# Rearranging the filler products, the ternary weight steps and their buffers around 128 attention units

## The chip, the cores and the metric

The kernel runs on one Trainium2 chip, on all eight cores. Each core computes one of the eight batch items and no core talks to another. The time is the device time in microseconds (us) of the slowest core.

## The reference, cut to what matters

```python
xn = layernorm(x)                                    # x: (8, 2048, 2048)
q = rope(xn @ Wq); k = rope(xn @ Wk); v = xn @ Wv    # 8 query heads, 2 key/value heads, 256 wide
scores = where(causal, q @ k.T / 16, -1e9)
out = softmax(scores) @ v
qp = q[..., :3] . dirs[h]; kp = k[..., :3] . dirs[h]
geo = where(causal, qp[:, None] * kp[None, :], -1e9)
geo_out = softmax(geo) @ v
out = out + head_scale[h] * (geo_out - out)
attn = out @ Wo
thr = 0.7 * mean(|W|, axis=-1)
ternary = where(W > thr, 1, where(W < -thr, -1, 0))  # W: (2048, 2048)
result = x + attn + (xn @ ternary.T + bias)
```

## The kernel before, in words

Three stages follow one another. Stage one normalizes and turns x into `xnT`, which stays in SBUF, and makes the values, the keys and three quarters of head 0's queries. Stage two, some 230 to 1009 us on the core shown, is a loop over 128 units in slots `s`, one unit per slot: head `h`, row block `qt` of 128 rows (0 to 15), with `g = qt // 4` and `j = qt % 4`. A unit is `w = 128 * (qt + 1)` columns wide, so the units of a head grow from 128 to 2048 columns. Stage three multiplies the attention output by Wo and adds the ternary result, which waits in DRAM (`y_dram`).

In slot `s`:

- TensorE (PE) makes the scores of unit `s` (L720, L721, mask L723), then a part of the product of probabilities and values of a finished group of four units (`weigh`, L738), then one filler product of 16 matmuls of 128x512 (L640): `Q`, half of a 512-column block of the next queries, or `F`, the ternary product of output block `o` (16 blocks) and token block `tb` (4). `main_job(s)` says which. Sometimes a tiny `QP` product follows (L665).
- VectorE (DVE) adds bias and the residual x to the F product of the slot before (`f_copy`, L912), finds the row maximum of unit `s` from PSUM (L962), makes the diagonal block of the geometric term (L938), scales and adds the two exponentials of unit `s - 1` (L975, L976, L978), and then does extra work: a rotation of a query block (`rope`, L831 to L836) where `rope_at(s)` says so, and one quarter of a ternary step (`ternary(o, k)`, L853 for even k, L855 for odd k) where `tern_step(s)` says so.
- ScalarE (ACT) makes the geometric exponential (L1065, L1067), copies a Q product (`pair_copy`, L1009), makes the exponential of the scores (L1077), copies finished attention blocks (`out_copy`, L1053) and where `tern_step` gives k = -1 sums |W| of a weight block (`row_sum`, L1017), for which the block's 1 MB must have landed.
- SyncE's queue (SP) turns the probabilities of unit `s - 2` by a transposing DMA (`turn_p`, L468), turns a finished ternary block into `qf` (`turn_tern`, L445) where `tern_turn(s)` says so, and loads residual x for the next F (`load_xT`, L437), which first waits until the store that used that buffer has landed.
- GpSimd's queue (POOL) stores F results (L548) and attention blocks (L565) and loads query weights (L529), ternary weights (`tern_load`, L536) and output weights (L540).

The scores share four PSUM banks. Units with g = 0 take one bank, with g = 1 two, with g = 2 three and with g = 3 all four, so from `qt` = 8 on a unit's scores can only start when the exponential of the unit before has been made. The products share four other banks in the order of the list `JOBS`.

Per head h < 7 the fillers stand so: slots 0 and 1 Q of this head; 2 and 3, 4 and 5 the four F of block 2h; 6 and 7 Q; 8 and 9 F of block 2h+1; 10 and 11 Q; 12 and 13 F; 14 and 15 Q. Head 7 has F in slots 2 to 5 and 7 to 10, and no filler in 6 and 11 to 15. The ternary quarters stand in slots 2 to 5 and 9 to 12, `row_sum` in slots 1 and 8, `turn_tern` in slots 6 and 14, `rope` in slots 0, 2, 8 and 12. Weight halves are loaded in slots 6 and 7 and in 13 and 14. There is one `qf`, and three buffers `xy` for residual x and F results; x is loaded in the slot of the F before.

Of the kernel before, what the change touches and what calls it, by code (L numbers as in the profile page):

```python
# [24 lines left out]
def host_constants():  # L25
# [20 lines left out]
    d["maskG"] = m.astype(np.float32)  # L46
# [54 lines left out]
def main_job(s):  # L101


    if s >= NU:
        return None
    h, qt, g, j = unit(s)
    if qt < 2:
        return ("Q", h, 3, qt)
    if h == H - 1:
        k = qt - 2 if qt < 6 else qt - 3 if 7 <= qt < 11 else None  # L110
    elif g == 0:
        k = j - 2
    elif j < 2:
        k = 2 * g + j
    else:
        return ("Q", h + 1, g - 1, j - 2)
    return None if k is None else ("F", 2 * h + k // 4, k % 4)


def rope_at(s):  # L120

    if s >= NU:
        return None
    h, qt, g, j = unit(s)
    if qt == 2:
        return (h, 3)
    if j == 0 and g >= 2 and h < H - 1:
        return (h + 1, g - 2)
    if qt == 0 and h >= 1:
        return (h, 2)  # L130
    return None
# [8 lines left out]
def tern_step(s):  # L140

    if s >= NU:
        return None
    h, qt, _, _ = unit(s)
    if 1 <= qt <= 5:
        return 2 * h + 1, qt - 2
    if 8 <= qt <= 12 and h < H - 1:
        return 2 * h + 2, qt - 9
    return None


def tern_load(s):
# [4 lines left out]
    return {6: (2 * h + 2, 0), 7: (2 * h + 2, 1), 13: (2 * h + 3, 0), 14: (2 * h + 3, 1)}.get(qt)  # L157


def tern_turn(s):  # L160
# [4 lines left out]
    return 2 * h + 1 if qt == 6 else 2 * h + 2 if qt == 14 and h < H - 1 else None  # L165
# [35 lines left out]
F_NO = {key: k for k, key in enumerate(F_LIST)}  # L201
QP_NO = {key: k for k, key in enumerate(key for key, _ in JOBS if key[0] == "QP")}
# [31 lines left out]
def build_program():  # L234
# [19 lines left out]
    inp("maskG", [128, 128], F32)  # L254
# [5 lines left out]
    with ExitStack() as ctx:  # L260
# [35 lines left out]
        qf = new("qf", C, BF16)  # L296
# [7 lines left out]
        xy = [new(f"xy{k}", 512, F32) for k in range(3)]  # L304
# [3 lines left out]
        ltn = new("ltn", 1024, BF16)  # L308
# [3 lines left out]
        maskG = new("maskG_sb", 128, F32)  # L312
# [10 lines left out]
        cm = new("cm", 2 * NT * H, F32)  # L323
# [45 lines left out]
        d_qf = sem("d_qf")  # L369
        d_x = [sem(f"d_x{k}") for k in range(3)]  # L370
        d_y = [sem(f"d_y{k}") for k in range(3)]
# [43 lines left out]
        def _(sp):  # L415
            for dst, src in ((ident, "ident"), (dirs, "dirs"), (maskS, "maskS"), (maskG, "maskG"),
# [16 lines left out]
            def load_xT(k):  # L433
                _, o, tb = F_LIST[k]
                if k >= 3:
                    sp.wait_ge(d_y[k % 3], 16 * (k // 3))
                sp.dma_start(out=xy[k % 3][:],  # L437
                             in_=ap["XT"][o * 128:(o + 1) * 128, tb * 512:(tb + 1) * 512]
                             ).then_inc(d_x[k % 3], 16)

            def turn_tern(o):
                sp.wait_ge(v_q, 5 * o + 5)
                if o >= 1:
                    sp.wait_ge(p_job, JOB[("F", o - 1, 3)] + 1)
                sp.dma_start(out=qf[:].rearrange("p (c n) -> p c n", n=128), in_=tern[:],  # L445
                             transpose=True).then_inc(d_qf, 16)
# [3 lines left out]
            load_xT(0)  # L450
# [21 lines left out]
            for s in range(NU + 2):  # L472
# [18 lines left out]
                key = main_job(s)  # L491
                if key and key[0] == "F" and F_NO[key] + 1 < len(F_LIST):
                    load_xT(F_NO[key] + 1)

            sp.wait_ge(p_job, JOB[F_LIST[-1]] + 1)
            for h in range(H):
# [4 lines left out]
            for k in range(3):  # L501
                sp.wait_ge(d_y[k], 16 * len([f for f in range(len(F_LIST)) if f % 3 == k]))
# [15 lines left out]
        def _(gp):  # L518
# [26 lines left out]
            def store_y(k):  # L545
# [3 lines left out]
                             in_=xy[k % 3][:]).then_inc(d_y[k % 3], 16)  # L549
# [49 lines left out]
        def _(pe):  # L599
# [53 lines left out]
            def f_part(key, c0, c1):  # L653
                _, o, tb = key
                by_block(key, lambda c: qf[:, c * 128:(c + 1) * 128], c0, c1,
                         lambda: pe.wait_ge(d_qf, 16 * (o + 1)))
# [11 lines left out]
            pe.wait_ge(d_const, 16 * 6)  # L668
# [124 lines left out]
        def _(ve):  # L793
            ve.wait_ge(d_const, 16 * 6)
# [326 lines left out]
```

## Time and profile before

| | |
|---|---|
| median of two runs | 1252.98 us (1252.23 to 1253.72) |
| profiled execution, its own time | 1261.98 us |
| its span, slowest core (core 6) | 1260.4 us |
| spans of the eight cores | 1232.2 to 1260.4 us |
| mean granted TensorE clock, core 6 | 0.940 |
| TensorE matmul busy | 1098.0 us (87%) |
| VectorE busy | 755.6 us (60%) |
| ScalarE busy | 525.2 us (42%) |

All times in the rows are on core 6, counted from the start of its span. In a timeline row the first number is the start, the second the duration, and brackets at the end hold the idle time of that engine just before and what ended it. "x" stands ahead of a count.

### The profile page before, as it was taken

The page shows a single profiled execution, that of the slowest core. Times are in us where ns is not written, and L with a number is a line of the kernel's source. Part 1 is how long each engine was busy: PE and PEld are TensorE (multiplying, and loading weights), DVE is VectorE, ACT ScalarE, POOL GpSimd, SP SyncE. Part 2 cuts the span into 40 slices and gives each one's busy share as a digit, 9 for nine tenths or more (in the row PEclk, how much of TensorE's full clock was granted, in tenths as well). Part 3 has the DMA queues.
Part 4 walks back from the last instruction along what each step waited for, and adds up shares of the span by engine and source line. Part 5 has one row for each costly group of instructions (what it writes and reads, how often), then busy time and mean ns, then how long its engine had stood idle before and what let it go on. Part 6 is the DMA issues. An engine that isn't in the chain of part 4 may idle for free.

```text
span 1260.4 us, 18526 instructions; the slowest of 8 cores (1232.2 to 1260.4 us)
## 1 busy us (share of the span) xinstructions
PE 1098.0 (87%) x5416; PEld 512.4 (41%) x5416; DVE 755.6 (60%) x1685; ACT 525.2 (42%) x982; POOL 165.6 (13%) x285
## 2 busy tenths in 40 slices
PE   0779779888989998998998899898897669999997
PEld 0334334434444443443443444444443224444443
DVE  3544545688778778778778778877875611211211
ACT  2323422466556656556656656556554510000000
POOL 2000000111111110120120120121111002211111
PEclk9889889899998998999998999998997689999999
DMA  9934203495984994994898898995888388995452
GB/s 206 243 88 156 80 9 91 86 192 132 170 186 95 197 193 94 187 191 116 178 177 150 177 179 156 179 189 119 165 137 156 72 233 236 215 280 170 134 165 86
DMA packets 254371, 197.50 MB, mean 157 GB/s; under 512 B 185016, under 2 KB 213816, under 8 KB 252224
## 3 DMA queue, kind: packets, MB, share of 16 engines
q1 hardware_dynamic: 206752, 116.57, 43.2%
q0 software_dynamic: 47520, 79.74, 27.7%
q8 instruction: 46, 0.75, 0.3%
q14 instruction: 53, 0.43, 0.1%
HBM read 131.22 MB, written 41.98 MB: 137 GB/s over the span
## 4 chain that ended last, share of the span: by engine, by line
PE 71%; DVE 10%; issue 8%; DMA 6%; ACT 3%; SPq 1%; another core or an unknown queue 0%; DVEq 0%; ACTq 0%; POOL 0%; POOLq 0%
PE ps_t L640 14%; PE ps_j L640 12%; PE ps_s L761 9%; PE ps_t L738 5%; PE ps_s L720 5%; PE ps_s L721 5%; PE ps_j L761 4%; PE ps_t L761 4%; PE ps_s L640 4%; DVE nmx L962 3%; PE ps_j L738 3%; PE ps_s L626 3%; DMA pt<-es 2%; PE ps_t L614 1%; DMA wf<-WF 1%
## 5 line engine op out<-in xcount | busy, mean ns | idle before, releaser
L1077 ACT ACTIVATE es<-ps_s,nmx 128x128 bf16<-128x128 f32 (+15 forms) x128 | 149.2, 1165 | 200.8 <-DVE nmx L962 190.8
L962 DVE TENSOR_REDUCE nmx<-ps_s 128x1 f32<-128x128 f32 (+15 forms) x128 | 164.9, 1288 | 81.7 <-PE ps_s L723 81.7
L1065 ACT ACTIVATE eg<-kpb,nmg,qp 128x128 bf16<-128x128 bf16 (+14 forms) x120 | 148.7, 1239 | 79.3 <-DVE es L978 79.3
L720 PE MATMUL ps_s<-kT,qT 128*128 128x512 bf16 (+2 forms) x320 | 122.0, 381 | 61.5 <-ACT es L1077 59.5
L640 PE MATMUL ps_t<-xnT,qf 128*128 128x512 bf16 x512 | 118.0, 384 | 8.1 <-DMA qf<-tern 8.1
L721 PE MATMUL ps_s<-kT,qT 128*128 128x512 bf16 (+2 forms) x320 | 120.0, 387 | 0.0
L640 PE MATMUL ps_j<-xnT,qf 128*128 128x512 bf16 x512 | 115.7, 379 | 0.2 <-DMA qf<-tern 0.2
L640 PE MATMUL ps_t<-xnT,wq 128*128 128x512 bf16 x480 | 110.4, 384 | 0.0
L640 PE MATMUL ps_j<-xnT,wq 128*128 128x512 bf16 x480 | 110.1, 383 | 0.0
L978 DVE TENSOR_TENSOR es<-es,eg 128x128 bf16<-128x128 bf16 (+15 forms) x128 | 92.8, 725 | 13.7 <-DVE es L976 0.5
L989 DVE TENSOR_TENSOR yb<-ps_s,yb 128x512 f32<-128x512 f32 x32 | 20.2, 684 | 119.4 <-PE ps_s L761 115.0
L565 POOL DMA_DIRECT2D ao_dram<-ao x64 | 35.6, 556 | 419.7 <-ACT ao L1053 397.2
L640 PEld LDWEIGHTS ps_t<-xnT,qf 128*128 128x128 bf16 x512 | 50.2, 99 | 68.5 <-issue 11.5
L720 PEld LDWEIGHTS ps_s<-kT,qT 128*128 128x128 bf16 x320 | 33.0, 103 | 107.3 <-issue 79.2
L975 DVE TENSOR_SCALAR eg<-eg,sums 128x128 bf16<-128x128 bf16 (+15 forms) x128 | 64.7, 505 | 14.4 <-DVE sums L971 1.0
L614 PE MATMUL ps_t<-ident_sb,xn 128*128 128x128 bf16 x256 | 21.7, 252 | 57.3 <-ACT xnT L999 33.2
L640 PEld LDWEIGHTS ps_j<-xnT,qf 128*128 128x128 bf16 x512 | 48.9, 98 | 55.1 <-issue 0.9
L640 PEld LDWEIGHTS ps_j<-xnT,wq 128*128 128x128 bf16 x480 | 47.0, 99 | 55.7 <-issue 4.5
L640 PEld LDWEIGHTS ps_t<-xnT,wq 128*128 128x128 bf16 x480 | 46.8, 99 | 54.9 <-issue 3.4
L548 POOL DMA_DIRECT2D y_dram<-xy x64 | 35.2, 550 | 245.5 <-DVE xy L912 235.7
L738 PE MATMUL ps_t<-pt,vt 128*128 128x512 bf16 x248 | 55.4, 368 | 10.2 <-DMA pt<-es 10.0
L976 DVE TENSOR_SCALAR es<-es,sums 128x128 bf16<-128x128 bf16 (+15 forms) x128 | 64.0, 500 | 0.0
(161 smaller groups left out, 1651.4 us busy)
## 6 DMA issues: line engine op xcount, KB each, us to landing
xt<-X SPq DMA_DIRECT2D x16, 1024.0 KB, 9.6
wf<-WF POOLq DMA_DIRECT2D x32, 512.0 KB, 6.6
xy<-XT SPq DMA_DIRECT2D x64, 256.0 KB, 5.5
y_dram<-xy POOLq DMA_DIRECT2D x64, 256.0 KB, 4.5
yb<-y_dram SPq DMA_DIRECT2D x64, 256.0 KB, 6.8
OUTT<-yb POOLq DMA_DIRECT2D x64, 256.0 KB, 3.8
cs<-CS SPq DMA_DIRECT2D x36, 256.0 KB, 4.3
wq<-WQ POOLq DMA_DIRECT2D x32, 256.0 KB, 7.7
```

Source lines behind the costliest of these rows:

```text
L626: m = pe.matmul(o, xnT[:, lo:lo + 128], wv[:, c * 512:(c + 1) * 512], start=c == 0, stop=c == NCH - 1)
L640: m = pe.matmul(o, weight(c), xnT[:, x:x + 512], start=c == 0, stop=c == NCH - 1)
L720: pe.matmul(o, q0, kT[:, k0:k0 + w], start=True, stop=False)
L721: m = pe.matmul(o, q1, kT[:, k0 + T:k0 + T + w], start=False, stop=kt < g)
L738: m = pe.matmul(o[:, q0:512], vt[:, v0:v0 + 128], p[:, kc * 512 + q0:(kc + 1) * 512], start=kc == 0, stop=kc == last)
L761: m = pe.matmul(obank(4 * o + tb), wo[o // 4][c // 8][:, (c % 8) * 512 + (o % 4) * 128:(c % 8) * 512 + (o % 4) * 128 + 128], aoT[:, c * T ...
L962: ve.reduce_max(nmx[s % 2][:], ps_s[:, b0:b0 + (s % NT + 1) * 128], AX.X, negate=True).then_inc(v_mx, 1)
L975: ve.tensor_scalar(g_[:, 0:kl], g_[:, 0:kl], sm[:, 7:8], None, ALU.mult).then_inc(v_sc, 1)
L976: ve.tensor_scalar(e[:, 0:kl], e[:, 0:kl], sm[:, 6:7], None, ALU.mult).then_inc(v_sc, 1)
L978: ve.tensor_tensor(e[:, 0:kl], e[:, 0:kl], g_[:, 0:kl], ALU.add).then_inc(v_pc, 1)
L1065: ac.activation(e[:, 0:kl - 128], kpb[h % 2][:, 0:kl - 128], AF.Exp, bias=nmg[:, s:s + 1], scale=qp[:, s:s + 1], accum_out=sm[:, 2:3])
L1077: ac.activation(es[s % 3][:, 0:kl], ps_s[:, b0:b0 + kl], AF.Exp, bias=nmx[s % 2][:], accum_out=sm[:, 0:1]).then_inc(a_es, 1)
```

## The change

- `main_job`: per head h < 7, Q of this head in slots 0 and 1, the four F of block 2h in 2 to 5, the six Q of the next head in 6 to 11, the four F of block 2h+1 in 12 to 15. Head 7: F in 2 to 5 and 12 to 15, nothing in 6 to 11.
- `rope`: slots 0, 2, 8 and 10 instead of 0, 2, 8 and 12.
- `ternary`: block 2h+1 in slots 0 (quarter 0), 1 (quarters 1 and 2) and 3 (quarter 3); block 2h+2 in slots 7 (0 and 1) and 9 (2 and 3). `row_sum` in slots 6 and 15, that of block 1 ahead of the loop. Weight halves loaded in slots 4 and 5 and in 13 and 14. `turn_tern` in slots 4 and 10, into one of two `qf`.
- Four `xy` buffers; x is loaded three slots ahead of its product.
- The scaling takes both per-row factors in one instruction, so the small multiply ahead of it (L971) goes.
- `maskG` and `ltn` go (to make room); `maskS` serves both, `tern` is written in place, `cm` is held in bf16.
- The loads of stage three wait for the F product of their own token block.

```diff
 def main_job(s):
...
     if qt < 2:
         return ("Q", h, 3, qt)
-    if h == H - 1:
-        k = qt - 2 if qt < 6 else qt - 3 if 7 <= qt < 11 else None
-    elif g == 0:
-        k = j - 2
-    elif j < 2:
-        k = 2 * g + j
-    else:
-        return ("Q", h + 1, g - 1, j - 2)
-    return None if k is None else ("F", 2 * h + k // 4, k % 4)
+    if qt < 6:
+        return ("F", 2 * h, qt - 2)
+    if qt >= 12:
+        return "F", 2 * h + 1, qt - 12
+    return ("Q", h + 1, (qt - 6) // 2, qt % 2) if h < H - 1 else None
...
-    if j == 0 and g >= 2 and h < H - 1:
-        return (h + 1, g - 2)
+    if qt in (8, 10) and h < H - 1:
+        return (h + 1, (qt - 8) // 2)
...
-def tern_step(s):
+def tern_steps(s):
...
-    if 1 <= qt <= 5:
-        return 2 * h + 1, qt - 2
-    if 8 <= qt <= 12 and h < H - 1:
-        return 2 * h + 2, qt - 9
-    return None
+    odd = {0: [0], 1: [1, 2], 3: [3]}
+    even = {7: [0, 1], 9: [2, 3]}
+    if qt in odd:
+        return 2 * h + 1, odd[qt]
+    return (2 * h + 2, even[qt]) if qt in even and h < H - 1 else None
+
+def tern_sum(s):
...
+    return {6: 2 * h + 2, 15: 2 * h + 3}.get(qt)
...
-    return {6: (2 * h + 2, 0), 7: (2 * h + 2, 1), 13: (2 * h + 3, 0), 14: (2 * h + 3, 1)}.get(qt)
+    return {4: (2 * h + 2, 0), 5: (2 * h + 2, 1), 13: (2 * h + 3, 0), 14: (2 * h + 3, 1)}.get(qt)
...
-    return 2 * h + 1 if qt == 6 else 2 * h + 2 if qt == 14 and h < H - 1 else None
+    return 2 * h + 1 if qt == 4 else 2 * h + 2 if qt == 10 and h < H - 1 else None
...
+F_SLOT = [s for s in range(NU) if main_job(s) and main_job(s)[0] == "F"]
+NX = 4
+X_AHEAD = 3
...
             def load_xT(k):
                 _, o, tb = F_LIST[k]
-                if k >= 3:
-                    sp.wait_ge(d_y[k % 3], 16 * (k // 3))
+                if k >= NX:
+                    sp.wait_ge(d_y[k % NX], 16 * (k // NX))
...
             def turn_tern(o):
                 sp.wait_ge(v_q, 5 * o + 5)
-                if o >= 1:
-                    sp.wait_ge(p_job, JOB[("F", o - 1, 3)] + 1)
+                if o >= 2:
+                    sp.wait_ge(p_job, JOB[("F", o - 2, 3)] + 1)
...
-                key = main_job(s)
-                if key and key[0] == "F" and F_NO[key] + 1 < len(F_LIST):
-                    load_xT(F_NO[key] + 1)
-
-            sp.wait_ge(p_job, JOB[F_LIST[-1]] + 1)
+                if s + X_AHEAD in F_SLOT:
+                    load_xT(F_SLOT.index(s + X_AHEAD))
             for h in range(H):
+                sp.wait_ge(p_job, JOB[("F", NT - 1, h // 2)] + 1)
...
                 if join:
-                    ve.wait_ge(v_sm, 3 * u + 2)
-                    ve.tensor_tensor(sm[:, 6:8], sm[:, 4:6], hs2[:, 2 * h:2 * h + 2], ALU.mult
-                                     ).then_inc(v_sm, 1)
-                if join:
-                    ve.wait_ge(v_sm, 3 * u + 3)
-                    ve.tensor_scalar(g_[:, 0:kl], g_[:, 0:kl], sm[:, 7:8], None, ALU.mult).then_inc(v_sc, 1)
-                    ve.tensor_scalar(e[:, 0:kl], e[:, 0:kl], sm[:, 6:7], None, ALU.mult).then_inc(v_sc, 1)
+                    ve.wait_ge(v_sm, 2 * u + 2)
+                    ve.tensor_scalar(g_[:, 0:kl], g_[:, 0:kl], sm[:, 5:6], hs2[:, 2 * h + 1:2 * h + 2],
+                                     ALU.mult, ALU.mult).then_inc(v_sc, 1)
+                    ve.tensor_scalar(e[:, 0:kl], e[:, 0:kl], sm[:, 4:5], hs2[:, 2 * h:2 * h + 1],
+                                     ALU.mult, ALU.mult).then_inc(v_sc, 1)
...
+            row_sum(1)
...
```

## Rows read from the trace of the kernel before

**Rows 1.** Chain in order of time: filler of slot 0, heads 1 and 7

```profile
323.32 3.45 PE ps_t L640 x16
...
909.23 3.45 PE ps_t L640 x16
```

**Rows 2.** Who waited for whom: us in total, times, longest us

```profile
PE ps_s L720 <- ACT es L1077: 59.5, 25, 5.0
...
ACT tern L1017 <- DMA wf<-WF: 29.3, 7, 5.6
```

**Rows 3.** Timeline, PE, head 3: first scores of slots 9, 10, 11, 13, 14, 15, 0

```profile
564.48 0.38 PE L720 MATMUL ps_s<-kT,qT 128*128 128x512 bf16 x1
...
572.17 0.38 PE L720 MATMUL ps_s<-kT,qT 128*128 128x512 bf16 x1 [2.69 <-ACT es L1077]
...
579.41 0.38 PE L720 MATMUL ps_s<-kT,qT 128*128 128x512 bf16 x1
...
590.55 0.38 PE L720 MATMUL ps_s<-kT,qT 128*128 128x512 bf16 x1
...
599.30 0.38 PE L720 MATMUL ps_s<-kT,qT 128*128 128x512 bf16 x1 [2.95 <-ACT es L1077]
...
607.41 0.38 PE L720 MATMUL ps_s<-kT,qT 128*128 128x512 bf16 x1
...
614.16 0.22 PE L720 MATMUL ps_s<-kT,qT 128*128 128x128 bf16 x1 [0.38 <-ACT es L1077]
```

**Rows 4.** Timeline, DVE, head 3: rope and ternary of slot 12, maximum of slot 13

```profile
591.02 0.68 DVE L831 TENSOR_TENSOR qT<-raw,cs 128x1024 bf16<-128x1024 bf16 x1
...
593.28 1.28 DVE L855 SCALAR_TENSOR_TENSOR tern<-wf,thr,ltn 128x1024 bf16<-128x1024 f32 x1
...
595.21 2.02 DVE L962 TENSOR_REDUCE nmx<-ps_s 128x1 f32<-128x1792 f32 x1
```

**Rows 5.** Timeline, ACT, head 3: row_sum of slot 8

```profile
567.00 1.91 ACT L1017 ACTIVATE tern<-wf 128x2048 bf16<-128x2048 f32 x1 [3.32 <-DMA wf<-WF]
```

**Rows 6.** Timeline, POOL, head 3: stores of slots 5 and 7, weight half

```profile
548.93 0.54 POOL L565 DMA_DIRECT2D ao_dram<-ao  x1 [1.89 <-ACT ao L1053]
...
560.34 0.54 POOL L536 DMA_DIRECT2D wf<-WF  x1
```

**Rows 7.** Groups by line and shape, DVE: both kinds of ternary quarter

```profile
L855 DVE SCALAR_TENSOR_TENSOR tern<-wf,thr,ltn 128x1024 bf16<-128x1024 f32 x32 | 40.9, 1277 | 0.0
...
L853 DVE TENSOR_SCALAR ltn<-wf,thr 128x1024 bf16<-128x1024 f32 x32 | 24.0, 750 | 1.7
```

**Rows 8.** Timeline, SP queue: turn_tern of slots 6 and 14; head 7, slot 5

```profile
550.69 3.62 SPq L445 DMA_TRANSPOSE qf<-tern  x1
...
602.19 8.22 SPq L445 DMA_TRANSPOSE qf<-tern  x1
...
932.73 1.46 SPq L468 DMA_TRANSPOSE ptb<-es  x1
```

**Rows 9.** Timeline, DVE and PE, head 3: unit 3's sum, slot 6's value product

```profile
542.65 0.42 DVE L978 TENSOR_TENSOR es<-es,eg 128x512 bf16<-128x512 bf16 x1
...
551.25 0.54 PE L738 MATMUL ps_t<-ptb,vt 128*128 128x512 bf16 x2
```

**Rows 10.** Timeline, PE, head 7: first scores and waits, slots 6, 7, 13, 15

```profile
939.67 0.38 PE L720 MATMUL ps_s<-kT,qT 128*128 128x512 bf16 x1
...
943.50 0.54 PE L738 MATMUL ps_j<-ptb,vt 128*128 128x512 bf16 x2 [2.85 <-DMA ptb<-es]
...
953.64 5.86 PE L640 MATMUL ps_t<-xnT,qf 128*128 128x512 bf16 x16 [8.11 <-DMA qf<-tern]
...
986.89 0.58 PE L720 MATMUL ps_s<-kT,qT 128*128 128x512 bf16 x1 [2.27 <-ACT es L1077]
...
1002.27 0.38 PE L720 MATMUL ps_s<-kT,qT 128*128 128x512 bf16 x1 [2.42 <-ACT es L1077]
```

**Rows 11.** SP queue's waits, 905 to 1010 us

```profile
SPq L436 <- DMA y_dram<-xy: 5.8, 1, 5.8
```

## What I expect, worked out before the run

> **What bounds the kernel now.** TensorE is the busiest engine by far (87% of the span, in the table above) and leads the page's chain, so the question is where TensorE stands still inside the loop and which of those stops the change touches. The chain in order of time gives the length of a head: from head 1 to head 7 the filler of slot 0 starts every (909.23 - 323.32) / 6 = 97.65 us [rows 1]. The table of waits names the stop: first scores waiting for the exponential of the unit before, 59.5 us in 25 times, and beside it ScalarE's row_sum waiting for weights, 29.3 us in 7 times [rows 2]. The timeline of TensorE shows where: in head 3 one stop at slot 10 (2.69 us) and one at slot 14 (2.95 us) [rows 3]. Both come back in heads 0 to 6. Each has its own cause. At slot 14 VectorE is late: rope, a ternary quarter and f_copy stand in front of the maximum of slot 13, which starts at 595.21 although its scores began at 590.55 [rows 3, 4]. At slot 10 ScalarE is late: row_sum stood 3.32 us waiting for the second weight half [rows 5]. Head 7 is a case of its own: 2.85 and 8.11 us of waiting for turned tiles, then five units without filler [rows 10], all because SP waited for a store of y before it could turn the block [rows 11].
>
> **Slot 14's stop goes.** From the scores of slot 13 to those of slot 15 it is 16.86 us [rows 3]. What would it be with VectorE free? Slot 15 shows the loop of scores, maximum, exponential and next scores alone: 614.16 - 607.41 = 6.75 us [rows 3]. A unit of 128 columns less needs about 0.35 us less (two matmuls of 128 columns 3.45 / 32 = 0.11 [rows 1], the maximum 2.02 / 14 = 0.14 [rows 4], the exponential about 0.1). So slots 13 and 14 would take 6.05 + 6.40 = 12.45 us. The change leaves only f_copy in slots 12 to 15, and that fits in while the scores are made. Gain 16.86 - 12.45 = 4.4 us a head, times 7 heads: **31 us**. It holds more than the stop itself because the matmuls after it run at the slow clock for a while. With none of that it is the 2.95 us alone, less 0.6 us by which the bare loop exceeds the products: 16 us is the low end.
>
> **Slot 10's stop becomes one at slot 8, and smaller.** Slots 9 and 10 took 579.41 - 564.48 = 14.93 us [rows 3]. Without the stop they are product bound; I count 4.86 and 5.56 us (scores of 10 and 11 blocks at 0.11, value parts 0.2 and 0.86, filler 3.45), so 4.5 us too much in head 3, and the wait of ScalarE there was 3.32 where the mean of the seven is 29.3 / 7 = 4.19 [rows 2, 5]: 5.3 us a head. In the new order the second half is issued behind slot 5's store, which ended at 549.5 [rows 6], and lands as long after as the old one did (567.0 - 560.34 = 6.7 us [rows 5, 6]), at 556.2. Then come row_sum with its read-out (2.1 us) and, at row_sum's pace of 1.91 us for 2048 columns [rows 5] and a fixed part, the geometric exponential of slot 7 (1.5 in two pieces), pair_copy (0.5) and the exponential (1.3): 561.6. TensorE wants the scores of slot 8 two products behind its value part of slot 6, 551.25 [rows 9] + 0.4 + 3.45 + 0.9 + 0.2 + 3.45 = 559.6: a stop of 2 us, which with the mean's extra 0.9 us and part of a slow clock I price at 3. Gain 2.3 us a head: **16 us**. Bounds 0 (the loads now meet the query weights of slots 2 and 3 and land late) and 5.3 us a head (they land before they are wanted), 0 to 37.
>
> **VectorE's load moves into slots 7 to 10, where units are already wide.** rope costs 593.28 - 591.02 = 2.26 us [rows 4], two quarters 0.75 + 1.28 = 2.0 [rows 7]. The two f_copies of those slots (0.7 each) leave, and each unit saves some 0.3 us because the small multiply and its wait are gone. Slot by slot, from the start of one maximum: slot 8 needs 3.3 + 2.26, slot 9 3.5 + 2.0 and 0.6 for QP's copies, slot 10 3.7 + 2.26, against 4.86, 5.56 and 5.45 us of TensorE. The maximum of slot 9 starts 0.5 us late, that of 10 1.3, that of 11 0.9. TensorE has about half a microsecond to spare in each, so it stops 0.3, 0.8 and 0.8 us: 1.9 us a head, **-13 us**. Bounds 0 and -31: that is slot 14's 4.4 us, the row that shows such a queue in front of a maximum. In narrow slots 0, 1 and 3 VectorE falls up to 2 us behind, which costs nothing since units 0 to 3 have a bank each and only wait for the exponential of slot 15.
>
> **SP's queue.** turn_tern moves from slot 6 to slot 4, ahead of turn_p of unit 3, which slot 6 needs; the one of slot 14 moves to 10, with three slots to recover. The turn holds the queue 3.62 us in quiet and 8.22 us beside weight loads [rows 8]. Unit 3 was ready at 543.1 and TensorE wanted it at 551.25 [rows 9]. Quarter 3 stands one unit ahead of that, so I place the turn's start near 537.5 and unit 3, with less in front of it, at 542: the queue is free at 541 to 546, in time. I take 0 in heads 1 to 6, and 5 us for head 0 (no value products before slot 6, so less time) and head 7 together: **-5 us**. Upper bound in the rivals. x three slots ahead with four buffers: the f_copy never waited long for x, so nothing in heads 0 to 6. row_sum in slot 15 and the one ahead of the loop stand beside idle ScalarE: 0. Two homes and the waits of the last loads: 0, since SP reaches those behind the last turn_p in any case.
>
> DMA: Bandwidth & Descriptors in the Trainium skill, section "Queues, rings and completion order", says that a completion increment is written only after every earlier write of the same DMA engine, also those of other queues. By it unit 3's small transfer could not report before the turned block and the weight half ahead of it, so it speaks against slot 4. By that rule the term would be that of the second rival instead of -5. The trace agrees with the rule: in head 7 unit 3's turn, issued at 932.73, released TensorE only at 943.50 [rows 8, 10].
>
> **Head 7.** From the scores of slot 6 to those of slot 15 it is 1002.27 - 939.67 = 62.6 us [rows 10]. After: slots 6 and 7 without filler some 3.3 us each (VectorE's work in them); slots 13 and 14 without filler took 1002.27 - 986.89 = 15.4 us, so 7.5 and 7.9, and 0.45 less for each 128 columns at the slow clock gives 5.2, 5.65, 6.1 and 6.55 for slots 8 to 11, sum 23.5. Slots 12 to 14 with filler 5.8 + 6.05 + 6.4, and 2.4 for one filler at the slow clock (5.86 against 3.45 [rows 1, 10]). Together 50.8: gain 11.8, and 1.5 more in slot 15 and behind it (scores at full clock, 0.7 back for f_copy): **13 us**. Bounds 5 and 17.
>
> **Sum.** 31 + 16 - 13 - 5 + 13 = 42 us off the profiled execution's 1261.98 us. The median of the runs shown is 9 us lower, but the stops are those of every head, so the same 42 us would give 1211. Four terms have their likely error on one side (weights landing late, the queue on VectorE), so I take 37: **1216 us**.
>
> **Rivals.** *Half the gain is eaten*: the weights in slot 5 land as late as they did in slot 7 (term 0) and VectorE's queue in slots 9 to 11 costs 3 us a head (-21). 31 + 0 - 21 - 5 + 13 = 18: 1235 us. For it: slots 2 to 6 already carry query weights, the next kpb row and the stores, and row_sum waited in all seven heads [rows 2]. Against: no x loads and only small turns there.
>
> *The turned block delays unit 3 in every head* (slower side). If SP's queue is held 8.22 us [rows 8] from 537.5 on, unit 3's turn is issued at 545.7; with the 10.8 us of head 7 (943.50 - 932.73 [rows 8, 10]) it lands at 556.5, 5.3 us behind the want, and with a slow clock of some 2 us behind it that is 7.3 us in 8 heads, 58 us in place of 5: 42 - 53 = -11, so 1264 us. It beats the gain once the stop at slot 6 with its slow clock passes 42 / 8 + 0.6 = 5.9 us a head.
>
> *Two per-row factors make the scaling slower.* No row shows a scaling with two factors read per row. Nearest are L853, two operations with one such factor, 750 ns for 1024 fp32 columns, and L855, 1277 ns [rows 7]. If two factors dropped it to one column a nanosecond, 17408 columns a head in two instructions would cost some 27 us more, VectorE would need about 100 us a head and bound the loop: some 1285 us. L853 shows that a second operation is free, so I take no cost. VectorE: DVE Perf Modes, section "Mode 4×_2P — both tricks at once", in the Trainium skill has the second operation in pipeline slices of its own, which would make it free too.
>
> **How the numbers follow.** The forecast (1216, its own range 1200 to 1228) 0.58; half the gain 0.27; unit 3 late 0.07; slow scaling 0.03; 0.05 for a larger gain, with the weights in time (below 1198). The range reaches from 1198 to 1241. A measurement of this kernel can tell 2% from no change, 25 us; below 1228 lies nearly all of the forecast and the larger gain, and little of the second case: faster 0.64, same 0.28, slower 0.08.
>
> **What would show it.** Right: no stop of the first scores at slot 14, one at slot 8 of about 2 us following row_sum's wait, three of less than 1 us at slots 10 to 12, head 7 without a wait for qf, a head of about 92.5 us. Wrong: TensorE waiting for ptb at slot 6 beyond heads 0 and 7; stops over 2 us at slots 10 to 12; L975 and L976 longer than before at the same width.

## The result and the profile after

The changed kernel is slower: the ratio of its time to that of the kernel before, both on the same chip, is 1.024, with a 95% interval of 1.020 to 1.029. Its median was 1298.98 us over 11 runs, some of them in a state in which one die is slowed whatever the kernel; before had 1258.93 us there, and ratios here and below leave disturbed runs out. The forecast was 1216 us. The profiled execution took 1288.76 us, its slowest core 1287.2 us against 1260.4 us before.

Names and slots stay; line numbers move by a few: the products' line is 642, first scores 722, second 723, weighing 740, the exponential 1081, turn_tern 447, turn_p 471, row_sum 1019, the scaling 974 and 976.

The page of the changed kernel (slowest core, core 2): its chain by engine and by line, and the group of the value products, whose last column is idle time and who ended it. `ptb` holds the turned probabilities of the even groups of units (g 0 and 2), `pt` those of the odd ones, and `es` the probabilities before the turn:

```profile
PE 49%; DVE 16%; DMA 15%; issue 13%; SPq 3%; ACT 2%; DVEq 1%; POOL 0%; another core or an unknown queue 0%; ACTq 0%; POOLq 0%
DMA ptb<-es 9%; PE ps_s L763 9%; PE ps_j L642 9%; PE ps_t L642 5%; PE ps_t L763 4%; PE ps_j L763 4%; DVE nmx L964 4%; PE ps_s L642 4%; PE ps_s L628 3%; PE ps_s L722 3%; PE ps_s L723 3%; DMA wv<-WV 2%; PE ps_t L740 2%; SPq L447 2%; DMA pt<-es 2%
...
L740 PE MATMUL ps_t<-ptb,vt 128*128 128x512 bf16 (+3 forms) x125 | 29.8, 361 | 64.0 <-DMA ptb<-es 62.3
```

The transfer of turned tiles that the value product (`weigh`) reads, ptb, is now 9% of the chain; DMA as a whole had 6% before. The waits of the same core (us in total, times, longest) are those of [rows 2] for the changed kernel:

```profile
PE ps_t L740 <- DMA ptb<-es: 62.3, 7, 12.8
...
PE ps_s L722 <- ACT es L1081: 31.7, 38, 3.1
...
PE ps_j L740 <- DMA ptb<-es: 6.7, 1, 6.7
```

The waits of first scores for the exponential, 59.5 us before [rows 2], have fallen to 31.7 as meant, but TensorE now waits 69.0 us in 8 times for ptb, once in every head; before, it was 4.8 us in two times on core 6. TensorE's timeline in head 4, with its stops in brackets, shows where the new one stands and what is left of the old ones [rows 3]:

```profile
678.52 0.52 PE L740 MATMUL ps_t<-ptb,vt 128*128 128x384 bf16 x1 [12.76 <-DMA ptb<-es]
...
699.06 0.38 PE L722 MATMUL ps_s<-kT,qT 128*128 128x512 bf16 x1 [0.88 <-ACT es L1081]
...
705.60 0.38 PE L722 MATMUL ps_s<-kT,qT 128*128 128x512 bf16 x1 [0.82 <-ACT es L1081]
...
712.32 0.38 PE L723 MATMUL ps_s<-kT,qT 128*128 128x512 bf16 x1 [1.14 <-ACT es L1081]
...
723.83 0.38 PE L722 MATMUL ps_s<-kT,qT 128*128 128x512 bf16 x1 [0.22 <-ACT es L1081]
```

One stop of 12.76 us at the value product of slot 6, three of about 1 us at slots 10 to 12, and 0.22 us where 2.95 us stood at slot 14. The stop at slot 6 is 11.1, 12.0, 7.9, 2.0, 12.8, 8.7, 7.9 and 6.7 us in heads 0 to 7. First scores of slot 0 in heads 1 and 7 give the length of a head:

```profile
330.50 0.22 PE L722 MATMUL ps_s<-kT,qT 128*128 128x128 bf16 x1 [0.38 <-ACT es L1081]
...
941.15 0.22 PE L722 MATMUL ps_s<-kT,qT 128*128 128x128 bf16 x1 [0.38 <-ACT es L1081]
```

(941.15 - 330.50) / 6 = 101.8 us against 97.65 [rows 1]. The 26.8 us of the span are: heads 1 to 6 +25, head 0 +6, the start +3, head 7 and all behind it -7.

What does unit 3 wait for in slots 4 to 6? SP's queue and GpSimd's issues in head 4 (start, duration; SPq is the time in which a DMA instruction holds the queue), with unit 3's sum on VectorE and the exponential that the landing releases:

```profile
652.46 4.21 SPq L447 DMA_TRANSPOSE qf<-tern  x1
...
654.93 0.57 POOL L550 DMA_DIRECT2D y_dram<-xy  x1 [1.23 <-DVE tqb L903]
...
655.49 0.56 POOL L538 DMA_DIRECT2D wf<-WF  x1
...
656.85 0.43 DVE L979 TENSOR_TENSOR es<-es,eg 128x512 bf16<-128x512 bf16 x1
...
657.34 6.61 SPq L471 DMA_TRANSPOSE ptb<-es  x1
...
660.80 0.56 POOL L550 DMA_DIRECT2D y_dram<-xy  x1 [4.76 <-DVE xy L914]
...
663.84 0.54 POOL L538 DMA_DIRECT2D wf<-WF  x1
...
678.03 1.01 ACT L1081 ACTIVATE es<-ps_s,nmx 128x896 bf16<-128x896 f32 x1 [13.56 <-DMA ptb<-es]
```

Unit 3's sum ends at 657.28 and its turn starts at 657.34: in this head SP's queue did not make it late. It held the queue for 6.61 us, where unit 3's turn in head 3 of the kernel before took 1.29 us, and its tiles landed 20.6 us after its issue. Head 0 of the same core is another case:

```profile
252.29 11.58 SPq L447 DMA_TRANSPOSE qf<-tern  x1
...
255.25 0.43 DVE L979 TENSOR_TENSOR es<-es,eg 128x512 bf16<-128x512 bf16 x1
...
264.39 1.32 SPq L471 DMA_TRANSPOSE ptb<-es  x1
...
271.33 0.91 PE L740 MATMUL ps_t<-ptb,vt 128*128 128x512 bf16 x2 [11.09 <-DMA ptb<-es]
```

Here the block held the queue for 11.58 us, unit 3's turn was issued 8.7 us after its sum, and it landed 6.7 us later. From sum to issue it is 8.7, 1.5, 0.1, 0.1, 0.1, 0.6, 0.1 and 1.7 us in heads 0 to 7 of this core; the mean of the eight cores is 7.9 us in head 0 and 1.4 us in heads 1 to 7. So both the held queue and the late landing are there: on this core the first leads in head 0, the second in the others.

Time to landing, shortest, median and longest: turn_p into ptb before (core 6), then turn_tern and turn_p into ptb of the changed kernel (core 2).

```profile
DMA to landing us min/median/max: 2.2/4.7/10.5
```

```profile
DMA to landing us min/median/max: 4.3/7.1/22.8
...
DMA to landing us min/median/max: 2.3/4.8/20.6
```

The median of the ptb turns is as before; the longest doubled, and it is that of unit 3 in head 4. The clock adds its part (columns: length, busy time and count of PE, PEld, DVE, ACT, POOL, granted clock, DMA share, GB/s):

```profile
640.00:665.00 25.00, 24.76 (x130) 11.75 (x130) 18.00 (x52) 12.25 (x34) 7.63 (x12) 1.00 1.20 178
665.00:678.00 13.00, 0.76 (x5) 0.29 (x3) 3.56 (x8) 0.00 (x0) 0.54 (x1) 0.61 1.19 153
678.00:700.00 22.00, 20.55 (x98) 9.62 (x101) 14.57 (x29) 14.87 (x28) 1.48 (x3) 0.92 0.47 83
```

While TensorE stands, the DMA share is 1.19 (a share of 1 is all 16 engines busy as the profile counts it), at 153 GB/s; it was 1.20 in the 25 us before. The granted clock is 0.61 over the 13 us of the stop and 0.92 over the 22 us behind it.

### The profile page after: what moved, and what is told of

Same layout as the page of the kernel before. It is cut to its first block, busy times and chain, and to the rows that moved or that the text cites. A ratio compares the mean times of both kernels' runs of the same rounds, so it can differ in the third digit from the quotient of the medians.

```text
span 1287.2 us, 18170 instructions; the slowest of 8 cores (1244.7 to 1287.2 us)
## 1 busy us (share of the span) xinstructions
PE 1083.2 (84%) x5311; PEld 507.2 (39%) x5416; DVE 751.8 (58%) x1557; ACT 529.7 (41%) x982; POOL 170.0 (13%) x285
## 4 chain that ended last, share of the span: by engine, by line
PE 49%; DVE 16%; DMA 15%; issue 13%; SPq 3%; ACT 2%; DVEq 1%; POOL 0%; another core or an unknown queue 0%; ACTq 0%; POOLq 0%
DMA ptb<-es 9%; PE ps_s L763 9%; PE ps_j L642 9%; PE ps_t L642 5%; PE ps_t L763 4%; PE ps_j L763 4%; DVE nmx L964 4%; PE ps_s L642 4%; PE ps_s L628 3%; PE ps_s L722 3%; PE ps_s L723 3%; DMA wv<-WV 2%; PE ps_t L740 2%; SPq L447 2%; DMA pt<-es 2%
## 5 line engine op out<-in xcount | busy, mean ns | idle before, releaser
L722 PE MATMUL ps_s<-kT,qT 128*128 128x512 bf16 (+3 forms) x315 | 112.0, 355 | 34.0 <-ACT es L1081 31.7
L642 PE MATMUL ps_j<-xnT,wq 128*128 128x512 bf16 x472 | 119.1, 408 | 0.8 <-issue 0.4
L723 PE MATMUL ps_s<-kT,qT 128*128 128x512 bf16 (+3 forms) x314 | 108.4, 357 | 5.0 <-ACT es L1081 4.9
L642 PE MATMUL ps_t<-xnT,qf 128*128 128x512 bf16 x486 | 111.3, 379 | 0.5
L740 PE MATMUL ps_t<-ptb,vt 128*128 128x512 bf16 (+3 forms) x125 | 29.8, 361 | 64.0 <-DMA ptb<-es 62.3
L642 PEld LDWEIGHTS ps_j<-xnT,wq 128*128 128x128 bf16 x480 | 49.8, 104 | 64.9 <-issue 18.2
L974 DVE TENSOR_SCALAR eg<-eg,sums,hs 128x128 bf16<-128x128 bf16 (+15 forms) x128 | 71.6, 560 | 0.4 <-issue 0.2
L976 DVE TENSOR_SCALAR es<-es,sums,hs 128x128 bf16<-128x128 bf16 (+15 forms) x128 | 71.6, 559 | 0.0
L740 PE MATMUL ps_t<-pt,vt 128*128 128x512 bf16 (+3 forms) x242 | 56.0, 375 | 11.4 <-DMA pt<-es 9.9
```

The lines of the kernel that those rows point to most:

```text
L642: m = pe.matmul(o, weight(c), xnT[:, x:x + 512], start=c == 0, stop=c == NCH - 1)
L722: pe.matmul(o, q0, kT[:, k0:k0 + w], start=True, stop=False)
L723: m = pe.matmul(o, q1, kT[:, k0 + T:k0 + T + w], start=False, stop=kt < g)
L740: m = pe.matmul(o[:, q0:512], vt[:, v0:v0 + 128], p[:, kc * 512 + q0:(kc + 1) * 512], start=kc == 0, stop=kc == last)
L974: ve.tensor_scalar(g_[:, 0:kl], g_[:, 0:kl], sm[:, 5:6], hs2[:, 2 * h + 1:2 * h + 2], ALU.mult, ALU.mult).then_inc(v_sc, 1)
L976: ve.tensor_scalar(e[:, 0:kl], e[:, 0:kl], sm[:, 4:5], hs2[:, 2 * h:2 * h + 1], ALU.mult, ALU.mult).then_inc(v_sc, 1)
```

## The experiments

Theory A: the turned block, issued ahead of unit 3's tiles, makes them land late. Theory B: the weight halves moved to slots 4 and 5 crowd the DMA engines. The first four kernels set the two against each other; "waits for ptb" below are TensorE's, summed over the kernel.

**The block behind unit 3.**
```
-    return 2 * h + 1 if qt == 4 else 2 * h + 2 if qt == 10 and h < H - 1 else None
+    return 2 * h + 1 if qt == 5 else 2 * h + 2 if qt == 10 and h < H - 1 else None
```


> The changed kernel with one edit: the turn of the odd ternary block stands in slot 5, behind the turn of unit 3, instead of slot 4, ahead of it. Theory A (the block in front of unit 3 in SP's queue makes unit 3 late): TensorE's waits for ptb fall from 69 us on the slowest core to about 15 us (heads 0 and 7), the time falls by some 40 us to about 1250. Theory B (the weight halves of slots 4 and 5 crowd the DMA engines, wherever the block stands): the waits fall by less than a third, the time by less than 15 us. Either way row_sum in slot 6 may now wait for the block's turn, a stop of up to 4 us at slot 8.

Ratio to before 0.983 (0.970 to 0.996), spans 1209 to 1229 us. Nothing is left out, and one number is changed. The waits for ptb fell as theory A had it, to 15.4 us on the slowest core, and the time by more than it had: from the change to this kernel the mean span of the eight cores falls by 54.8 us and their mean wait for ptb by 51.1 us. SP's queue and TensorE in head 4 of core 2:

```profile
609.46 13.35 SPq L471 DMA_TRANSPOSE ptb<-es  x3
...
622.97 4.47 SPq L447 DMA_TRANSPOSE qf<-tern  x1
...
629.99 0.33 PE L740 MATMUL ps_t<-ptb,vt 128*128 128x384 bf16 x1
```

Units 1 to 3 go first, the block after them, and the value product of slot 6 has no stop although both weight halves are issued at the same places (619.67 and 628.02). On the slowest core (core 7) a head took (885.91 - 321.49) / 6 = 94.1 us, and 92.4 to 94.2 us on the eight cores, against 93.9 to 97.65 us before.

**The block made small**, 2 of 16 tiles for odd blocks from block 3 on (14 of the 16 tiles of their ternary weights are left out, and the product reads what the buffer held).
```
+                nc_ = 2 if o >= 3 and o % 2 == 1 else 16
-                sp.dma_start(out=qf[o % 2][:].rearrange("p (c n) -> p c n", n=128), in_=tern[:],
-                             transpose=True).then_inc(d_qf[o % 2], 16)
+                sp.dma_start(out=qf[o % 2][:, 0:nc_ * 128].rearrange("p (c n) -> p c n", n=128),
+                             in_=tern[:, 0:nc_ * 128], transpose=True).then_inc(d_qf[o % 2], 16)
```


> The changed kernel, but the turn of each odd ternary block from block 3 on turns 2 of its 16 tiles (the rest of that home keeps old data, so part of the ternary result is wrong); same place in slot 4, same instructions otherwise. Theory A: waits for ptb at slot 6 go in heads 1 to 6, time down by 40 us. Theory B: they shrink by the 3.1 us or so that 14 tiles take, since the weight halves still stand in front: time down by 10 to 20 us.

**The halves made small**, 128 of 1024 columns for even blocks from block 2 on (the rest of their weights isn't loaded).
```
+                n_ = 128 if o >= 2 and o % 2 == 0 else 1024
-                gp.dma_start(out=wf[:, q * 1024:(q + 1) * 1024],
...
+                gp.dma_start(out=wf[:, q * 1024:q * 1024 + n_],
...
```


> The changed kernel, but each weight half of an even block from block 2 on (slots 4 and 5) loads 128 of its 1024 columns (part of the ternary result is wrong). Theory A: waits for ptb as before this edit, 60 us or more, time within 10 us of the changed kernel. Theory B: waits for ptb at slot 6 nearly gone, time down by 40 us.

**Both made small.**

> The changed kernel with both of these reductions (2 of 16 tiles turned for odd blocks, 128 of 1024 columns loaded for even blocks; part of the ternary result is wrong). Both theories: no waits at slot 6 in heads 1 to 6, the time 45 to 55 us below the changed kernel. What the two single reductions give together beyond this says how far each alone is enough.

Ratios: 0.981 (0.971 to 0.990), 0.988 (0.984 to 0.992) and 0.972 (0.960 to 0.985). TensorE's waits for ptb in us, mean of the eight cores, with head 0 apart, since its block is turned in full in all of them (its halves are small where halves are):

```
                                     head 0   heads 1 to 7   per head of these
before                                 4.9        1.3            0.2
the change                            13.6       44.7            6.4
block behind unit 3                    5.1        2.0            0.3
block small, halves full              13.6        4.4            0.6
halves small, block full               8.3       13.9            2.0
both small                             8.2        1.7            0.2
```

The change and the last three rows make a square of four cases: 6.4, 0.6, 2.0 and 0.2 us a head. Theory A was right on the small block. On the small halves neither was: A had 60 us of waits or more and a time within 10 us of the change, B had the waits nearly gone and 40 us less. The time fell about as B had it (0.988 against 1.024), but 22.2 us of waits were left. Either neighbour made small takes most of the loss away. What names the block's place as the cause is the kernel with the block behind unit 3, in which block and halves are both in full and only the order in SP's queue is another; the halves beside it make a small delay a large one.

The four waits do not add, and that is in part because a wait hides what is in time. Where SP's queue is free, unit 3's turn is issued some 8.2 us before TensorE wants its tiles, and only a later landing shows as a wait. The landings themselves, from issue, mean of heads 1 to 7 on the eight cores, are 5.0 us with both small, 6.6 with the halves in full, 8.7 with the block in full and 13.0 with both. Over the 5.0 us that is 1.6, 3.7 and 8.0 us: more than the sum, 5.3, but not by as much as the waits suggest.

Head 0, which keeps its block when the others' are small, keeps its 13.6 us. In the changed kernel 7.9 us from sum to issue belong to it, time in which the block held the queue; with the block behind unit 3 they are 0.1 us.

**One base and three variants.** The kernel with the block in slot 5 was run again, and three edits were made to it.

> The same kernel as the one with the odd block turned in slot 5, once more, as the base of the other three. Both theories expect its earlier ratio of 0.983 again, within 0.01.

Ratio 0.980 (0.975 to 0.986).

*The loads a slot later:*
```
-    even = {7: [0, 1], 9: [2, 3]}
+    even = {9: [0, 1], 11: [2, 3]}
...
-    return {6: 2 * h + 2, 15: 2 * h + 3}.get(qt)
+    return {7: 2 * h + 2, 15: 2 * h + 3}.get(qt)
...
-    return {4: (2 * h + 2, 0), 5: (2 * h + 2, 1), 13: (2 * h + 3, 0), 14: (2 * h + 3, 1)}.get(qt)
+    return {5: (2 * h + 2, 0), 6: (2 * h + 2, 1), 13: (2 * h + 3, 0), 14: (2 * h + 3, 1)}.get(qt)
...
-    return 2 * h + 1 if qt == 5 else 2 * h + 2 if qt == 10 and h < H - 1 else None
+    return 2 * h + 1 if qt == 5 else 2 * h + 2 if qt == 13 and h < H - 1 else None
```


> The odd block is turned in slot 5 and the halves of the even block's weights are loaded in slots 5 and 6 (the sum of rows in slot 7, ternary quarters in 9 and 11, turn in 13). If what is left of the stops on unit 3 (15 us on the slowest core) comes from loads that are in flight with its turned tiles, they go, and the time falls by 5 to 12 us below the kernel with the turn in slot 5. If the loads only carry the crowding with them, the sum of rows waits for them in slot 7 instead (1 to 4 us a head) and the time is the same or up to 8 us more.

Ratio 0.977 (0.970 to 0.983), the lowest of the complete kernels: it beats both the kernel before and the change. Against the block in slot 5 alone (0.983 and 0.980) the difference is inside the intervals, so 5 to 12 us less are not shown. The waits for ptb fell from 6.1 to 4.0 us, mean of the eight cores. Row_sum waited 1.0 us for weights in the whole kernel, so the second case did not come.

*The scaling with one factor again:*
```
+                    ve.wait_ge(v_sm, 3 * u + 2)
+                    ve.tensor_tensor(sm[:, 6:8], sm[:, 4:6], hs2[:, 2 * h:2 * h + 2], ALU.mult
+                                     ).then_inc(v_sm, 1)
...
-                    ve.tensor_scalar(g_[:, 0:kl], g_[:, 0:kl], sm[:, 5:6], hs2[:, 2 * h + 1:2 * h + 2],
-                                     ALU.mult, ALU.mult).then_inc(v_sc, 1)
+                    ve.tensor_scalar(g_[:, 0:kl], g_[:, 0:kl], sm[:, 7:8], None, ALU.mult).then_inc(v_sc, 1)
```


> The odd block is turned in slot 5 and the scaling of the two halves takes one factor per row again, with the small product of the factors ahead of it as before the change (110 us... no: 2 x 55 ns less in the scaling of each unit, one small instruction of some 60 ns more). The theory that the scaling's two factors cost nothing on the path expects the same time within 3 us. The rival, that VectorE's chain sets the units' ends in slots 10 to 12 and in head 7, expects 128 x 0.05 us at most, up to 6 us less.

Ratio 0.983 (0.977 to 0.989), no difference from the base that could be measured. Two rows of VectorE, of the kernel with one factor and of the one with two:

```profile
658.67 0.55 DVE L977 TENSOR_SCALAR eg<-eg,sums 128x1280 bf16<-128x1280 bf16 x1
```

```profile
651.32 0.61 DVE L974 TENSOR_SCALAR eg<-eg,sums,hs 128x1280 bf16<-128x1280 bf16 x1
```

The second factor, with the second operation that takes it, costs 60 ns at 1280 columns. It is 54 ns at 128 columns (254 and 308 ns) and about as much at 2048, so a fixed price and not one per column; over all widths the mean goes from some 505 to 560 ns. The small product that it replaces and its wait cost slightly more, as the stops at slots 10 to 12 show: 0.96, 0.97 and 1.07 us with one factor in one head, 0.88, 0.82 and 0.93 with two.

*Head 7's last products in slots 8 to 11:*
```
+    if h == H - 1:
+        return ("F", 2 * h + 1, qt - 8) if 8 <= qt < 12 else None
     if qt >= 12:
         return "F", 2 * h + 1, qt - 12
```


> The odd block is turned in slot 5, and the last head's four products of its second block stand in slots 8 to 11, not 12 to 15. In the kernel with the turn in slot 5 the unfilled slots 6 to 11 of the last head show five stops of TensorE, 15.6 us in sum, and slots 12 to 15 none. If narrow units need the products more than wide ones, four of five stops go (10 to 12 us) and stops of less than 3 us come up in slots 12 to 15: 8 us less in all. If the wide units are as much bound by ScalarE and VectorE, stops of 2 to 4 us come up in each of slots 12 to 15 and the time is the same within 4 us.

Ratio 0.982 (0.976 to 0.988): no difference. TensorE in unfilled slots of head 7, first slots 8 to 10 of the kernel with the block in slot 5 (core 7), then slots 13 to 15 of this one (core 4, whose lines stand two further on):

```profile
927.54 0.58 PE L722 MATMUL ps_s<-kT,qT 128*128 128x512 bf16 x1 [6.45 <-ACT es L1081]
...
932.74 0.58 PE L722 MATMUL ps_s<-kT,qT 128*128 128x512 bf16 x1 [2.27 <-ACT es L1081]
...
938.39 0.58 PE L722 MATMUL ps_s<-kT,qT 128*128 128x512 bf16 x1 [2.94 <-ACT es L1081]
```

```profile
937.72 0.38 PE L724 MATMUL ps_s<-kT,qT 128*128 128x512 bf16 x1 [3.11 <-ACT es L1083]
...
944.97 0.58 PE L724 MATMUL ps_s<-kT,qT 128*128 128x512 bf16 x1 [3.29 <-ACT es L1083]
...
952.84 0.38 PE L724 MATMUL ps_s<-kT,qT 128*128 128x512 bf16 x1 [3.16 <-ACT es L1083]
```

The stop at slot 8 stays (4.75 us on core 4), since slots 6 and 7 are unfilled in both. The others move to where there is no product and are a little longer in the wide slots: 3.11, 3.29 and 3.16 us against 2.27, 2.94, 2.29 and 2.81. That is the second of the two expectations.

**The order kept, the loads where they were.** The block stays in slot 4; halves in slots 6 and 7, row_sum in 8, quarters in 9 and 11, the even block's turn in 13.

> The odd block is still turned in slot 4, ahead of unit 3's tiles in SP's queue, but the halves of the even block's weights are loaded in slots 6 and 7 as before the change (sum of rows in slot 8, quarters in 9 and 11, turn in 13); nothing is left out. If the loads crowd the tiles, TensorE's waits for ptb are 15 to 30 us a core, as where the loads were made small, and the ratio is 0.98 to 0.99. If the order in SP's queue alone makes the stop, they stay at 50 to 69 us and the time near that of the change.

**Block and loads both where they were**, in slot 6 and in slots 6 and 7; all else as in the kernel just above.

> The same, with the odd block turned in slot 6, as before the change: both the turn and the loads stand where they did, and the rest of the change is kept (products in the narrow units, ternary steps in slots 0, 1, 3, 9, 11, four homes for residual inputs, two factors). If the turn and the loads are the whole of the loss, TensorE waits under 10 us for ptb and the time is that of the kernel with the turn and the loads in slot 5, 0.977 within 0.006. If the gain needs the early loads too, the sum of rows waits for its weights again in slot 8, 1 to 4 us a head, and the ratio is 0.985 to 0.995.

Ratios 1.003 (0.998 to 1.008) and 0.980 (0.973 to 0.987). Waits for ptb: 22.9 us a core (12 to 31) with the block in slot 4, of which 2.2 us a head in heads 1 to 7, about the 2.0 of the small halves; 2.5 us with the block in slot 6. The place of the block in SP's queue alone, the one number in which these two kernels differ, thus costs 2.3% with complete work. From 1.003 to the 1.024 of the change it is another 2%, which goes with the early halves; the two kernels differ in the slots of row_sum, of two ternary quarters and of the even block's turn as well. With the loads in slots 6 and 7 row_sum waits for weights as before (25.5 us in 7 times on the slowest core, 29.3 in [rows 2]), yet the time isn't measurably above that of the early loads. The expected ratio for the block in slot 4 was missed: the waits came as forecast if loads crowd the tiles, but 1.003 is above 0.98 to 0.99. With the small halves row_sum waited 0.2 us for weights in all; here it is 26.9 us. The first scores' waits for the exponential are 51.3 us here, mean of the eight cores, and 35.5 us with the small halves, which covers 16 of the 19 us between the two ratios. That row_sum's wait stands behind them is my reading and was not tested by itself: the kernel with both where they were has it too (49.8 us of such waits) and reaches 0.980.

**The residual inputs as before**, on the kernel with the loads a slot later.
```
-NX = 4
-X_AHEAD = 3
+NX = 3
+X_AHEAD = 1
```


> The turn in slot 5, the halves in slots 5 and 6, and the residual inputs as before the change: three homes, each loaded one slot ahead of its product. A load lands about 4 us after its issue and a slot of a narrow unit lasts 4 to 7 us. If that is still cover enough, the ratio stays at 0.977 within 0.004 and VectorE waits little for x. The rival: the copies come late in the narrow units, hold PSUM banks, and TensorE stops for a bank 1 to 2 us in each of the first filled slots, 8 us or more in all (0.983 or above).

Ratio 1.015 (1.006 to 1.023), 3.9% above its base, far more than the rival had it. The edit takes back both the fourth buffer and the lead of three slots, and no run tells the two apart. The slowest core's waits, SP's, VectorE's and ScalarE's:

```profile
SPq L438 <- DMA y_dram<-xy: 48.3, 7, 9.7
```

```profile
DVE xy L914 <- DMA xy<-XT: 47.8, 12, 7.2
```

```profile
ACT es L1081 <- DMA pt<-es: 67.3, 12, 8.7
```

And where it strikes, at the end of head 4 of that core:

```profile
727.83 1.99 SPq L439 DMA_DIRECT2D xy<-XT  x1
...
730.66 0.74 DVE L914 SCALAR_TENSOR_TENSOR xy<-ps_t,bias_sb,xy 128x512 f32<-128x512 f32 x1
...
730.82 15.88 SPq L471 DMA_TRANSPOSE pt<-es  x2
...
741.75 1.97 ACT L1081 ACTIVATE es<-ps_s,nmx 128x2048 bf16<-128x2048 f32 x1 [8.39 <-DMA pt<-es]
...
744.06 0.26 PE L722 MATMUL ps_s<-kT,qT 128*128 128x128 bf16 x1 [7.45 <-ACT es L1081]
...
745.05 0.75 DVE L914 SCALAR_TENSOR_TENSOR xy<-ps_j,bias_sb,xy 128x512 f32<-128x512 f32 x1 [7.20 <-DMA xy<-XT]
```

SP waits for a store of y before it may load the next residual, and behind that wait stand the turns of the widest units. Their es buffer comes free late, so the exponential of slot 15 and the scores of slot 0 wait: 3.7 to 7.8 us at slot 0 in each of heads 1 to 7. TensorE never waits for a copy there, only for exponentials (91.8 us in 48 times), so the rival named the wrong way: the queue was short, not the banks.

## Why the prediction was wrong

**The step that failed is "SP's queue".** It said 0 in heads 1 to 6 and 5 us for heads 0 and 7. Measured, TensorE waited 69.0 us for ptb on the slowest core and 39 to 69 us on all, against 2 to 10 before. That is the first of its own signs of being wrong, a wait for ptb at slot 6 in every head. Its order of events was right for head 4, where the queue was free when unit 3's sum was done (657.28, turn at 657.34). It then took a turn's usual landing for granted: the tiles landed 20.6 us after issue, behind the 16 tiles of the block issued 4.9 us ahead and beside both weight halves, and 13.0 us after issue on the mean of heads 1 to 7 on all cores. In head 0 its order of events failed too: the block held the queue for 11.58 us, where 3.62 to 8.22 us had been counted. With 69 in place of 5 the same sum gives 42 + 5 - 69 = -22, so 1284 us, against the 1288.76 us of the profiled execution. That this comes so near is in part luck, since the sum starts from core 6 of the kernel before and the 69 us are of core 2 of the changed one, and since the other gains were smaller than counted, as said below.

**Rival two had the path and nearly the price of the stop**, at a chance of 0.07. Its reason, a queue held for 8.22 us, is what happened in head 0 and in part in heads 1, 2 and 7; in the others the landing made the stop. It forecast 7.3 us a head with the slow clock in it; the stops alone have a mean of 8.6 us on core 2 and of 58.2 / 8 = 7.3 us on the eight cores. It put the decision at 5.9 us a head: core 2 was slower than before, and core 3's 39.3 / 8 = 4.9 us went with a span of 1244.7 us, about its 1246.3 of before. Its time, 1264 us, was still too low, as the rest of its sum was that of the forecast.

It priced the landing by head 7's row, 10.8 us [rows 8, 10]. What stood beside unit 3's turn there was no block. GpSimd had issued two weight halves of stage three (512 KB each) 5.4 and 2.4 us ahead of it, and block 15 was turned only behind it:

```profile
927.29 0.77 POOL L540 DMA_DIRECT2D wo0a<-WO  x1
...
930.32 0.77 POOL L540 DMA_DIRECT2D wo0a<-WO  x1
...
941.91 7.24 SPq L445 DMA_TRANSPOSE qf<-tern  x1
```

So plain loads and stores, with no turned block ahead, went with more than twice a small turn's usual landing (10.5 us against a median of 4.7), and that was the evidence at hand. The prediction also laid this stop of 2.85 us to SP's wait for a store; the turn was issued at 932.73, 0.08 us after its sum, so no wait of SP delayed it.

DMA: Bandwidth & Descriptors in the Trainium skill, section "Queues, rings and completion order", has a completion written only after every earlier write of the same DMA engine, also of other queues. The runs agree with it: with 2 of 16 tiles ahead the stop is 0.6 us a head, with 16 tiles 6.4. They don't separate that rule from plain sharing of full DMA engines. I had this sentence in front of me, gave the rival 0.07, and set the term of heads 1 to 6 to zero by a count of queue time alone.

**Slot 14's stop**: right. It is 0.22 us in head 4 and under 0.6 us in every other head, and from the scores of slot 13 to those of slot 15 it is 12.43 us on core 2 (mean of heads 1 to 6), where 12.45 was forecast.

**Slot 10's stop becomes one at slot 8**: right in kind. In the change it hides behind the longer stop at slot 6, during which the weights land; row_sum's waits fell from 29.3 us to 7.1 in all. Where the block stands in slot 5 the stop at slot 8 comes up as 2.7, 2.6, 2.0, 2.3, 1.6 and 1.2 us in heads 0 to 5 of core 2 (forecast 2 us), and in three of these heads on core 7.

**VectorE's load in slots 7 to 10**: 0.88, 0.82 and 1.14 us measured at slots 10 to 12, forecast 0.3, 0.8 and 0.8. That is some 2.6 to 2.8 us a head in place of 1.9, about 6 us over the kernel. Where the block stands in slot 5 and there is a stop at slot 8, slots 10 to 12 have 0.22, 0.82 and 0.93 us, the 1.9 us of the forecast.

**Head 7**: from the first scores of slot 0 to the first of the output product 114.5 us against 121.7 before, a gain of 7 with a 6.7 us stop for ptb inside it; 9.9 us on the slowest core of the kernel with the block in slot 5. The forecast of 13 was within its bounds but high: in that kernel slots 8 to 11 without filler took 5.2 to 6.3 us as counted, but slot 8 began with a stop of 6.45 us.

**x three slots ahead**: I gave it 0 since VectorE had never waited long for x. In the new order, with the fourth buffer, it is worth 3.9%: without them the queue is held ahead of the widest units' turns. The zero held only for the kernel before, in which no load of x stood behind slot 13 of a head.

**The scaling**: forecast free, on the reading that L853 shows a second operation to be free; one row of 750 ns with no other to set beside it does not show that. No price per column was measured, which fits what the prediction cites from the Trainium skill, but the instruction was not free: it costs some 55 ns each, and the small product that goes gives that back.

**What is left without the failed term** is near the forecast in the length of a head and short of it in the gain. A head took 92.4 to 94.2 us on the eight cores with the block one slot later, where 92.5 was forecast. But the 97.65 us of before, from which the gain was counted, is the longest of eight cores, whose mean is 95.5; their mean is 93.1 with the block in slot 5. The ratios of 0.977 to 0.983 are at the upper end of the forecast's own range, 1200 to 1228 over 1253 or 0.958 to 0.980, and its 1216 would be 0.971. One small stop was counted nowhere: at slot 2 the value product now waits for pt, 0.8 us a head in the kernel with the block in slot 5 against 0.1 before (mean of the cores, heads 0 to 6).

## What to carry to other kernels

A transfer moved ahead of another one can cost the second more than the time for which it holds the queue: the second's landing grows too, here from 6.0 to 13.0 us (heads 1 to 7, block behind and ahead). Price it by the longest landing in the trace beside large transfers, look up which ones they were, and ask which small, urgent transfer now follows the big one. Here one slot later was worth 4% of the kernel. And when products are moved, list every transfer that the same queue must issue between them: a load that waits for a store in front of an urgent turn costs more than the load itself.

## What the runs showed that I had not expected

Two neighbours of an urgent turn do more than add, in its landing a little (1.6, 3.7 and 8.0 us over the quiet 5.0) and in TensorE's waits a lot (0.6, 2.0 and 6.4 us a head), since some 8.2 us of landing cost nothing. In the stop of head 4 the DMA share was 1.19 at 153 GB/s for 13 us. A share above 1 alone does not make a turn late: with the block in slot 5 it was 1.16 from 616 to 630 us, and slot 6 had no stop. Of 8011 packets between 645 and 685 us in the changed kernel 5040 were under 512 B; that these are the turned tiles', and that they are what fills the engines, is my reading and was not tested.

A TENSOR_SCALAR with a second operation and a second factor per row took 610 ns against 550 at 1280 columns of bf16, and a mean of 560 against 505 ns over all widths. Which of the two costs the 55 ns no run tells apart.
